# Attention block on one core: inverse root first on GpSimd, affine step on VectorE, renumbered PSUM banks, and the first batch's feed-forward work inside the last two attention iterations

## The chip, the cores and the metric

The kernel runs on 1 core of one Trainium2 chip. The metric is device time in microseconds (us) for one launch; lower is better. Four engines compute, each with an instruction list of its own that it works through in order: TensorE (PE: matrix products and transposes), VectorE (DVE), ScalarE (ACT) and GpSimd (POOL). SyncE (SP) only issues transfers. Engines meet through semaphores: an instruction that waits holds up all that is behind it in its engine's list. Products are written to PSUM banks, which ACT and DVE read.

## The reference

16 batches (`NB`) of 256 tokens with 256 features go through a conditioned RMS norm and one transformer layer with 16 heads of 16:

```python
xn = x * rsqrt(mean(x * x) + 1e-6) * rms_weight
x = xn * (1.0 + scale) + shift            # rows of emb(cond)
h = layer_norm(x) * (1.0 + scale1) + shift1
q, k, v = heads(h @ wq + bq), heads(h @ wk + bk), heads(h @ wv + bv)
q, k = rotary(q), rotary(k)
x = x + softmax(q @ k.T / 4, masked) @ v @ wo + bo
h = layer_norm(x) * (1.0 + scale2) + shift2
return x + gelu(h @ ff_w1 + ff_b1) @ ff_w2 + ff_b2
```

All arithmetic is float32; the large products split each operand into an upper and a lower part and use three passes (`mm3`).

## The kernel before

Two loops follow each other. `pipeline` runs an attention `iteration(b)` for b = -3 to 15, and b = 4 to 11 stand in a hardware loop. `feed_forward` then runs `ff_iteration(n)` for n = 1 to 16. Each engine's list is written out by hand, so the order of the calls in the five `iteration` functions is the schedule.

In iteration b four batches are in flight. Batch b gets its scores, exponentials and mix with the values. Batch s = b+1 gets a second set of scores for the row maxima (the softmax's shift). Batch f = b+2 gets its query and key projection, rotary step and transposition into stacks. Batch l = b+3 gets both norms.

- PE: `attend(p)`, p = 0 to 7, is `scores(b, p)` into bank s2 and `scores_for_max(s, p)` into bank s1, four matmuls each; the text calls them S_p and M_p. S_p waits until exp p-1 has read s2, M_p until maximum p-1 has read s1. Between them stand `mix` (`po`; four per batch), `stack` (transposes of `tok`), `maxima_t`, `rows_ab`, `project_qk`, `project_v`, `project_out` (`wo`) and `x_t` (transposes of the normalised rows `xh`).
- ACT: eight exponentials (L573), `mix_out` (L585, `po` to `oT`), stack copies (L596), `hi` (L605, L606), squares of x for the RMS norm (L664), and the affine step of the first layer norm (L710, at the end of the iteration, from PSUM to `hf`).
- DVE: eight maxima (L817), the upper part of hT (L853), `invert` (L837: the reciprocal of the softmax's sums), the scaling of x by `rin` (L865, L870), `rotate` (L826, L828), `val` (L887), layer-norm statistics and `xh` (L911), `residual` (L844).
- POOL: the lower part of hT (L433), `add_bo` (L441), `scale_mixed` (L406), `inverse_rms` (L420, L423: `rin`), `add` (L457: query and key after the rotary step), `lower` (L493, L494: `tok`), `rstd` (L501, L504).
- SP: `put_mixed` sends the mixed rows and the softmax's sums after each second `mix_out`. `invert` on DVE waits for those sums (`sums_in`).

The three banks mb0 to mb2 are shared by 16 uses per iteration, listed in `USES`: the bank of each use and the semaphore that frees it. `bank_free` makes PE wait for the use before it in the same bank.

The feed-forward of batch n is `ff1` (`w1`, 4 blocks of 12 matmuls), GELU on ACT, its upper and lower part (`g_upper` L950 on DVE, `g_lower` L534 on POOL), and `ff2` (`w2`, 4 blocks). `ff_iteration(n)` interleaves ff1(n) with ff2(n-1). The second layer norm of batch n+1 (`norm2`, `rstd2`, `x2_t`, `affine2`, `h2_upper`, `h2_lower`) stands in ff_iteration(n). For batches 0 and 1 it stands in and behind iteration 15, which also holds ff1(0, 0) and ff1(0, 1); ff1(0, 2), ff1(0, 3) and the four `gelu(0, i)` stand behind iteration 15. `project_out` of batches 14 and 15 stands in ff_iteration 1 and 2.

Of the kernel before, what the change touches and what calls it, by code (L numbers as in the profile page):

```python
# [33 lines left out]
P = 128  # L34
# [32 lines left out]
def build(nc, x_in, cond, cond_t, mask, wproj_t, rows48, vecs, bias_row, rope, ident_in,  # L67
          wqkv_in, wo_in, ada1_in, ada2_in, w1_in, w2_in, out):
    with ExitStack() as ctx:
# [193 lines left out]
        x2_bank0 = s1[:, 0].rearrange("p t n -> p (t n)")  # L263
# [18 lines left out]
        def _(sp):  # L282
# [65 lines left out]
            def iteration(b, par, hb):  # L348
                put_mixed(b - 1, 1 - par, 1)
# [34 lines left out]
        def _(pool):  # L384
# [29 lines left out]
            def iteration(b, par, hb):  # L414
# [13 lines left out]
                if first(b):  # L428
                    inverse_rms()
# [137 lines left out]
        def _(act):  # L567
# [64 lines left out]
            def gelu(n, i):  # L632

                if live(n):
                    wait(act, f1_done, 4 * n + i + 1)
                    wait(act, g_ready, 4 * (n - 1) + i + 1)
                    for u in range(2):
                        m = 2 * i + u
                        a = nc.scalar.activation(g_f[i][:, u, :], ff_bank(m), ACT.Gelu, bias=vec[:, V_F1 + m:V_F1 + m + 1])  # L639
                    a.then_inc(gelued, 1)  # L640

            def ff_iteration(n, par, hn):
                gelu(n, 0)
                gelu(n, 1)
                affine2(n + 1, mb[1])
# [5 lines left out]
            def iteration(b, par, hb):  # L651
# [3 lines left out]
                exp(b, 0)  # L655
                mix_out(b - 1, 1 - par, 3)
                stack(s, 1 - par, 1, 0)
                exp(b, 1)
                stack(s, 1 - par, 1, 1)
                if live(l):  # L660
                    wait(act, x_loaded[1 - par], (hb + 2 + par) * 16)
                    wait(act, rin_ready, l)
                    for t in range(NT):
                        q = nc.scalar.activation(sq_junk[:, t, :], X[:, bass.ds(l * NT + t, 1), :].rearrange("p o n -> p (o n)"),  # L664
# [628 lines left out]
```

## Time and profile before

| | |
|---|---|
| median of 3 runs (lowest to highest) | 618.12 us (618.04 to 618.26) |
| the profiled execution's own time | 619.01 us |
| its span, first to last instruction | 617.2 us |
| mean granted TensorE clock | 0.958 of full speed |
| busy: PE, weight loads, DVE, ACT, POOL | 553.4, 452.8, 402.1, 375.2, 361.1 us |
| chain that ended last, by engine | PE 75%, ACT 7%, DVE 6%, issue 6%, POOL 4%, DMA 1% |

The profile shows one execution. A row of its timeline gives the start, the duration, the engine, the line of the code, what is written and read, and in brackets how long the engine was idle before and what ended that wait. Matmuls overlap, so the distance from one start to the next tells more than a duration.

### The profile page before, as it was taken

How to read it: one execution, taken by the hardware profiler on the slowest of the kernel's cores; microseconds unless marked ns; L12 is line 12 of the kernel's file. 1: busy time of each engine (PE TensorE's matmuls, PEld its weight loads, DVE VectorE, ACT ScalarE, POOL GpSimd, SP SyncE). 2: the span in 40 equal slices, each digit the busy share in tenths (PEclk: the TensorE clock that was granted, in tenths of full speed). 3: DMA queues.
4: the chain of work that ended last, by engine and by line, in shares of the span. 5: the costliest groups of instructions: out<-in, count | busy, mean ns of one | idle time of the engine just before them, and what ended most of it. 6: DMA issues, size and time to landing. Idle time of an engine off the chain costs nothing.

```text
span 617.2 us, 15256 instructions
## 1 busy us (share of the span) xinstructions
PE 553.4 (90%) x5469; PEld 452.8 (73%) x5469; DVE 402.1 (65%) x684; ACT 375.2 (61%) x698; POOL 361.1 (59%) x451
## 2 busy tenths in 40 slices
PE   4458899899999999999999998786999999999997
PEld 4236666676677667667766765466999999999997
DVE  6566787788778778777877865524434565665541
ACT  5133677888897888889788877543343343333331
POOL 3363655557555755755575562326777777767764
PEclk9985699999999999999999998876999999999999
DMA  8300011122112112211211211111000000000011
GB/s 272 122 1 1 3 37 54 56 82 79 53 59 72 58 48 80 78 48 58 71 53 54 72 56 43 48 55 53 19 18 19 35 17 17 22 29 17 17 36 35
DMA packets 34894, 31.55 MB, mean 51 GB/s; under 512 B 7266, under 2 KB 33522, under 8 KB 34852
## 3 DMA queue, kind: packets, MB, share of 16 engines
q1 hardware_dynamic: 34852, 30.99, 15.5%
q8 instruction: 26, 0.43, 0.3%
q14 instruction: 16, 0.13, 0.1%
HBM read 17.61 MB, written 12.85 MB: 49 GB/s over the span
## 4 chain that ended last, share of the span: by engine, by line
PE 75%; ACT 7%; DVE 6%; issue 6%; POOL 4%; DMA 1%; SPq 0%; DVEq 0%; ACTq 0%; POOLq 0%
PE mb L984 32%; PE s L984 25%; PE po L984 10%; ACT prob L573 4%; PE mb L1073 3%; ACT stk L596 2%; PE mb L1083 2%; DVE nmax L817 2%; POOL qk L457 1%; PE mb L1138 1%; DMA prob<-in_ada 1%; DVE rot L828 1%; PE mb L1187 1%; DVE rot L826 1%; POOL tok L494 1%
## 5 line engine op out<-in xcount | busy, mean ns | idle before, releaser
L817 DVE TENSOR_REDUCE nmax<-s 128x4 f32<-128x1024 f32 x128 | 156.0, 1219 | 43.8 <-PE s L984 43.7
L573 ACT ACTIVATE prob<-s 128x1024 f32<-128x1024 f32 x128 | 132.5, 1035 | 26.7 <-PE s L984 26.2
L984 PE MATMUL s<-stk 64*128 64x256 f32 x1024 | 107.3, 319 | 15.7 <-ACT prob L573 12.0
L984 PE MATMUL s<-hT,tok 128*128 128x256 f32 x768 | 106.9, 290 | 3.2 <-ACT qk L639 3.2
L984 PEld LDWEIGHTS s<-stk 64*128 64x128 f32 x1024 | 74.6, 194 | 43.5 <-issue 16.0
L984 PE MATMUL mb<-w,stk 128*128 128x256 f32 x768 | 101.9, 282 | 2.1 <-POOL stk L534 2.1
L984 PEld LDWEIGHTS s<-hT,tok 128*128 128x128 f32 x768 | 99.3, 196 | 4.4 <-issue 4.4
L984 PEld LDWEIGHTS mb<-w,stk 128*128 128x128 f32 x768 | 96.2, 190 | 2.6 <-POOL stk L534 2.6
L984 PE MATMUL mb<-wqkv,hT 128*128 128x512 f32 (+1 forms) x384 | 80.2, 351 | 0.0
L596 ACT CAST stk<-mb 128x512 fp32r<-128x512 f32 x128 | 69.2, 597 | 17.4 <-PE mb L1073 16.6
L984 PE MATMUL po<-prob,val 128*32 128x256 f32 x1024 | 70.7, 395 | 0.0
L984 PEld LDWEIGHTS mb<-wqkv,hT 128*128 128x128 f32 x384 | 60.0, 192 | 9.2 <-issue 0.4
L639 ACT ACTIVATE qk<-s,vec 128x256 f32<-128x256 f32 x64 | 26.8, 473 | 63.8 <-PE s L984 63.8
L433 POOL TENSOR_TENSOR hT<-hf,hT 128x512 fp32r<-128x512 f32 x16 | 20.4, 1277 | 75.8 <-DVE hT L853 75.8
L457 POOL TENSOR_TENSOR qk<-rot 128x512 f32<-128x512 f32 x32 | 43.1, 1346 | 36.2 <-DVE rot L828 36.2
L950 DVE CAST stk<-rot 128x512 fp32r<-128x512 f32 x32 | 35.1, 1100 | 37.1 <-ACT rot L639 37.1
L534 POOL TENSOR_TENSOR stk<-qk,stk 128x512 fp32r<-128x512 f32 x32 | 41.5, 1299 | 27.1 <-DVE stk L950 27.1
L639 ACT ACTIVATE rot<-s,vec 128x256 f32<-128x256 f32 x64 | 26.8, 475 | 36.2 <-PE s L984 36.2
L534 POOL TENSOR_TENSOR stk<-rot,stk 128x512 fp32r<-128x512 f32 x32 | 41.4, 1295 | 11.3 <-DVE stk L950 11.3
L1073 PE MATMUL mb<-ident,tok 64*128 64x64 f32 x896 | 44.9, 239 | 0.0
L984 PEld LDWEIGHTS po<-prob,val 128*32 128x32 f32 x1024 | 27.1, 111 | 20.6 <-issue 1.9
L605 ACT CAST tok<-qk 128x512 fp32r<-128x512 f32 x32 | 19.8, 620 | 34.2 <-POOL qk L457 33.6
(137 smaller groups left out, 821.1 us busy)
## 6 DMA issues: line engine op xcount, KB each, us to landing
mixed<-oT SPq DMA_DIRECT2D x32, 256.0 KB, 2.2
X<-in_x SPq DMA_DIRECT2D x16, 256.0 KB, 3.5
on<-mixed SPq DMA_DIRECT2D x32, 128.0 KB
rbc<-rsums SPq DMA_DIRECT2D x32, 128.0 KB
out<-rot SPq DMA_DIRECT2D x16, 256.0 KB, 2.1
prob<-in_ada SPq DMA_DIRECT2D x2, 512.0 KB, 5.8
oT<-in_w SPq DMA_DIRECT2D x1, 1024.0 KB, 9.3
w_raw<-in_w SPq DMA_DIRECT2D x1, 1024.0 KB, 7.3
```

What stands on the lines that cost most here:

```text
L433: g.tensor_tensor(hT[:, par, 1], hf[:], hT[:, par, 0].bitcast(F32), ALU.subtract).then_inc(hT_ready, 1)
L457: g.tensor_tensor(qk[:, t, :], rot[:, t, 0, :], rot[:, t, 1, :], ALU.add).then_inc(summed, 1)
L534: g.tensor_tensor(g_l[:, par, m, :], g_f[i], g_h[:, par, m, :].bitcast(F32), ALU.subtract).then_inc(g_ready, 1)
L573: nc.scalar.activation(prob[:, (p // 2) % 2, 2 * (p % 2):2 * (p % 2) + 2].rearrange("p j t n -> p (j t n)"), s2[:].rearrange("p j t n -> p ...
L596: nc.scalar.copy(stk[:, :, par, 4 * u:4 * u + 4, c:c + STK], src).then_inc(stk_ready[u], 1)
L605: nc.scalar.copy(slots[:, 0, :, 1:3, :], src[:, 0].to_broadcast([P, NH, 2, HD]))
L639: a = nc.scalar.activation(g_f[i][:, u, :], ff_bank(m), ACT.Gelu, bias=vec[:, V_F1 + m:V_F1 + m + 1])
L817: v.tensor_reduce(dst[:, 8 * u:8 * u + 2, :, i:i + 1], s1[:], AX.X, ALU.max, negate=True).then_inc(maxed, 1)
L950: v.tensor_copy(g_h[:, par, 2 * i:2 * i + 2, :], g_f[i]).then_inc(g_hi, 1)
L984: return nc.tensor.matmul(o, lhs, rhs, start=start, stop=stop, skip_group_check=True)
L1073: a = nc.tensor.transpose(bank(halves[h])[:, c:c + STK], src[r, 4 * u + i, :].bitcast(F32), ident[r, r])
L1083: a = nc.tensor.transpose(bank(k)[:, t * P:(t + 1) * P], nmax[:, u, t, :], ident[:])
```

## The change

Attention loop, all iterations:

1. `inverse_rms` stands at the head of POOL's list, and `add_bo` at the end of it in all iterations. The squares on ACT are for batch b+4, one iteration earlier, in a function `square`.
2. The affine step of the first layer norm runs on DVE, between maximum 0 and maximum 1, ahead of the upper part of hT. ACT has none.
3. `mix(b-1, 3)` on PE stands behind M_1, no longer behind M_0. On ACT, `mix_out(b-1, 3)` stands behind exp 1 and the first pair of stack copies, and that pair is split around exp 1.
4. `USES` gives other banks to the 16 uses, and SP loads x at the head of its iteration.

Last iterations:

5. `norm2(0)` and `x2_t(0)` stand in iteration 14, `norm2(1)` and `norm2(2)` with their normalisation in iteration 15.
6. All of ff1(0) and all four `gelu(0, i)` stand in iteration 15. ff1(0) uses bank s1 alone, each half twice. `project_out(13)` writes to mb2.

```diff
-        USES = [(0, 1, by(stk_ready[1], 4, 1)), (1, 1, by(stk_ready[1], 4, 2)),
-                (2, 1, by(stk_ready[1], 4, 3)), (0, 1, by(stk_ready[1], 4, 4)),
...
+        USES = [(0, 1, by(stk_ready[1], 4, 1)), (2, 1, by(stk_ready[1], 4, 2)),
+                (1, 1, by(stk_ready[1], 4, 3)), (0, 1, by(stk_ready[1], 4, 4)),
...
-                if first(b):
-                    inverse_rms()
+                inverse_rms()
                 if live(f):
 
                     wait(pool, h_hi, f + 1)
...
-                if last(b):
+                if last(b + 1):
                     rstd2(0)
+                if last(b):
+                    h2_lower(0, 0)
+                    rstd2(1)
                 scale_mixed(b - 2)
-                if not first(b):
-                    inverse_rms()
...
+                add_bo()
+                if last(b):
+                    g_lower(0, 0, 0)
+                    g_lower(0, 0, 1)
+                    h2_lower(1, 1)
+                    rstd2(2)
+                    g_lower(0, 0, 2)
+                    g_lower(0, 0, 3)
...
             pipeline(pool, iteration)
-            h2_lower(1, 1)
             scale_mixed(NB - 2)
-            g_lower(0, 0, 0)
             on_lower(NB - 2)
-            g_lower(0, 0, 1)
+            h2_lower(2, 0)
             scale_mixed(NB - 1)
-            g_lower(0, 0, 2)
-            g_lower(0, 0, 3)
...
+            def square(n, loaded, count):
+
+                if live(n):
+                    wait(act, loaded, count)
+                    wait(act, rin_ready, n)
...
                 exp(b, 0)
+                if last(b):
+                    maxima_row(b, 1)
+                    affine2(0, mb[1])
+                stack(s, 1 - par, 1, 0, 0)
+                exp(b, 1)
+                stack(s, 1 - par, 1, 0, 1)
                 mix_out(b - 1, 1 - par, 3)
-                stack(s, 1 - par, 1, 0)
-                exp(b, 1)
                 stack(s, 1 - par, 1, 1)
...
                 exp(b, 4)
                 maxima_row(s, 0)
+                if last(b):
+                    gelu(0, 0)
+                    gelu(0, 1)
...
                 if last(b):
-                    act.wait_ge(summed, 2 * NB)
-                    act.wait_ge(tok_ready, 2 * NB)
-                if live(l):
-                    wait(act, xt_done, l + 1)
-                    wait(act, hT_ready, l)
-                    for k in range(KD):
-                        a = nc.scalar.activation(hf[:, k, :], bank(U_XT)[:, k * SEQ:(k + 1) * SEQ], ACT.Identity,
-                                                 bias=aff[:, 1, k, bass.ds(l, 1)], scale=aff[:, 0, k, bass.ds(l, 1)])
-                    a.then_inc(h_f, 1)
+                    gelu(0, 3)
...
             mix_out(NB - 1, 1, 3)
             on_upper(NB - 2)
-            gelu(0, 0)
-            gelu(0, 1)
-            gelu(0, 2)
-            gelu(0, 3)
+            affine2(2, mb[1])
...
                 maxima(s, 0)
                 if live(f):
+                    wait(dve, xt_done, f + 1)
+                    wait(dve, hT_ready, f)
+                    for k in range(KD):
+                        a = v.tensor_scalar(hf[:, k, :], bank(U_XT)[:, k * SEQ:(k + 1) * SEQ], aff[:, 0, k, bass.ds(f, 1)],
+                                            aff[:, 1, k, bass.ds(f, 1)], ALU.mult, ALU.add)
+                    a.then_inc(h_f, 1)
+                maxima(s, 1)
+                if live(f):
...
-                if last(b):
+                if last(b + 1):
                     norm2(0)
-                maxima(s, 1)
+                if last(b):
+                    h2_upper(0, 0)
+                    norm2(1)
                 maxima(s, 2)
...
-                    if p == 0:
+                    if p == 1:
                         mix(b - 1, odd, 3)
-                    elif p % 2 == 0:
+                    elif p and p % 2 == 0:
                         mix(b, par, p // 2 - 1)
...
+                if last(b):
+                    pe.wait_ge(pool_setup, 4)
+                    ff1(0, 0, 0)
                 rows_ab(b, l)
                 project_qk(b, f, par, 0)
                 attend(3)
+                if last(b):
+                    ff1(0, 0, 1)
...
             mix(NB - 1, 1, 3)
-            ff1(0, 0, 2)
-            ff1(0, 0, 3)
+            x2_t(2, mb[1])
             feed_forward(pe, ff_iteration)
```

On DVE the head of iteration 12 (the first behind the hardware loop) read before, from maximum 0 (L817) to the scaling of x (L865):

```order
L817 TENSOR_REDUCE nmax<-s 128x2x2
L853 CAST hT<-hf 128x512
L817 TENSOR_REDUCE nmax<-s 128x2x2 x2
L837 RECIPROCAL rsum<-sums 128x32
L865 SCALAR_TENSOR_TENSOR X<-X,rin,mb 128x256 x2
```

and reads now (L823 is the maximum, L859 the affine step, L867 the upper part of hT, L843 `invert`, L881 the scaling):

```order
L823 TENSOR_REDUCE nmax<-s 128x2x2
L859 TENSOR_SCALAR hf<-mb,aff 128x256 x2
L823 TENSOR_REDUCE nmax<-s 128x2x2
L867 CAST hT<-hf 128x512
L823 TENSOR_REDUCE nmax<-s 128x2x2
L843 RECIPROCAL rsum<-sums 128x32
L881 SCALAR_TENSOR_TENSOR X<-X,rin,mb 128x256 x2
```

The affine step is new on DVE, and the upper part of hT has moved behind maximum 1; `invert` still stands ahead of the scaling.

On ACT the head of the same iteration read before, from exp 0 (L573) over `mix_out(11, 3)` (L585) to exp 2, with the affine step (L710) of the iteration ahead of it:

```order
L710 ACTIVATE hf<-mb,aff 128x256 x2
L573 ACTIVATE prob<-s 128x1024
L585 COPY oT<-po 128x256
L596 CAST stk<-mb 128x2x4x64 x2
L573 ACTIVATE prob<-s 128x1024
L596 CAST stk<-mb 128x2x4x64 x2
```

and reads now (L567 exp, L590 stack copies, L579 `mix_out`):

```order
L567 ACTIVATE prob<-s 128x1024
L590 CAST stk<-mb 128x2x4x64
L567 ACTIVATE prob<-s 128x1024
L590 CAST stk<-mb 128x2x4x64
L579 COPY oT<-po 128x256
L590 CAST stk<-mb 128x2x4x64 x2
```

The affine step is gone, and `mix_out(b-1, 3)` has moved behind exp 1 and two stack copies.

On ACT the second half of iteration 15 now reads, from exp 4 to the last `mix_out` (L645 GELU, L634 the affine step of the second norm); before, no GELU and no table load stood there, and the only load of a GELU table stood behind the last exponential:

```order
L567 ACTIVATE prob<-s 128x1024
L645 ACT_TABLE_LOAD
L645 ACTIVATE qk<-s,vec 128x256 x4
L567 ACT_TABLE_LOAD
L567 ACTIVATE prob<-s 128x1024
L579 COPY oT<-po 128x256
L634 ACTIVATE hf<-mb,aff 128x256 x2
L567 ACTIVATE prob<-s 128x1024
L645 ACT_TABLE_LOAD
L645 ACTIVATE rot<-s,vec 128x256 x2
L567 ACT_TABLE_LOAD
L567 ACTIVATE prob<-s 128x1024
```

Behind these rows stand `mix_out`, one more table load and the last GELU; there are five such loads where there was one.

## Rows read from the trace of the kernel before

**Rows 1.** Stages: length, busy time (instructions) per engine, granted clock, DMA share, GB/s.

```profile
199.90:221.50 21.60, 20.34 (x242) 14.76 (x241) 16.96 (x28) 18.16 (x33) 13.01 (x19) 1.00 0.20 63
...
371.50:391.90 20.40, 16.54 (x188) 11.38 (x188) 11.41 (x11) 14.55 (x22) 6.40 (x5) 0.92 0.17 55
391.90:421.50 29.60, 21.43 (x183) 14.79 (x183) 7.41 (x21) 15.38 (x24) 8.05 (x9) 0.83 0.17 55
421.50:440.80 19.30, 17.18 (x113) 16.92 (x114) 10.01 (x17) 6.87 (x17) 15.26 (x14) 0.73 0.06 18
...
440.80:617.20 176.40, 173.06 (x1458) 172.67 (x1456) 91.48 (x178) 60.42 (x138) 122.40 (x113) 1.00 0.07 24
```

**Rows 2.** Timeline of PE over one turn of the attention loop.

```profile
215.68 0.30 PE L984 MATMUL mb<-ident_r,tok 64*128 64x64 f32 x2 [0.36 <-POOL tok L494]
...
216.26 1.00 PE L984 MATMUL s<-stk 64*128 64x256 f32 x8
...
221.49 0.73 PE L984 MATMUL s<-stk 64*128 64x256 f32 x8
222.16 1.07 PE L984 MATMUL po<-prob,val 128*32 128x256 f32 x16
...
223.75 0.72 PE L984 MATMUL s<-stk 64*128 64x256 f32 x8
...
226.03 0.74 PE L984 MATMUL s<-stk 64*128 64x256 f32 x8 [0.55 <-ACT prob L573]
...
243.06 0.74 PE L984 MATMUL s<-stk 64*128 64x256 f32 x8
```

**Rows 3.** Timeline of DVE over the same turn.

```profile
207.38 0.87 DVE L865 SCALAR_TENSOR_TENSOR X<-X,rin,mb 128x256 f32 x2 [0.66 <-POOL rin L423]
...
222.27 1.23 DVE L817 TENSOR_REDUCE nmax<-s 128x4 f32<-128x1024 f32 x1 [0.28 <-PE s L984]
223.41 0.42 DVE L853 CAST hT<-hf 128x512 fp32r<-128x512 f32 x1
...
227.95 0.34 DVE L837 RECIPROCAL rsum<-sums 128x32 f32<-128x32 f32 x1
```

**Rows 4.** Timeline of ACT over the same turn.

```profile
221.75 1.02 ACT L710 ACTIVATE hf<-mb,aff 128x256 f32<-128x256 f32 x2 [0.47 <-PE mb L1138]
222.66 1.02 ACT L573 ACTIVATE prob<-s 128x1024 f32<-128x1024 f32 x1
223.56 0.38 ACT L585 COPY oT<-po 128x256 f32<-128x256 f32 x1
```

**Rows 5.** Timelines of ACT and DVE at the two `invert` that waited for the sums.

```profile
393.48 0.37 ACT L585 COPY oT<-po 128x256 f32<-128x256 f32 x1
...
415.39 0.37 ACT L585 COPY oT<-po 128x256 f32<-128x256 f32 x1
...
397.52 0.35 DVE L837 RECIPROCAL rsum<-sums 128x32 f32<-128x32 f32 x1 [1.05 <-DMA sums<-oT]
...
418.43 0.35 DVE L837 RECIPROCAL rsum<-sums 128x32 f32<-128x32 f32 x1 [2.47 <-DMA sums<-oT]
```

**Rows 6.** Timelines of DVE and POOL: `xh`, with and without work of POOL beside it.

```profile
68.52 1.60 DVE L911 TENSOR_SCALAR xh<-X,mv,rstd 128x256 f32<-128x256 f32 x2
...
218.86 0.73 DVE L911 TENSOR_SCALAR xh<-X,mv,rstd 128x256 f32 x2
...
394.80 1.67 DVE L940 TENSOR_SCALAR xh<-X,mv,rstd 128x256 f32<-128x256 f32 x2 [1.09 <-POOL rstd L521]
...
68.37 1.28 POOL L441 TENSOR_TENSOR X<-X,bias_sb 128x512 f32<-128x512 f32 x1
```

**Rows 7.** Timeline of ACT at the change from exponential to GELU.

```profile
418.62 0.62 ACT L614 CAST onT<-onf 128x512 fp32r<-128x512 f32 x1 [2.85 <-POOL onf L406]
419.25 1.28 ACT L639 ACT_TABLE_LOAD   x1
420.55 1.57 ACT L639 ACTIVATE qk<-s,vec 128x256 f32<-128x256 f32 x4
```

**Rows 8.** Windows of 0.2 us; the two that hold the sums' last bytes.

```profile
226.20:226.40 0.20, 0.20 (x6) 0.20 (x8) 0.00 (x0) 0.20 (x2) 0.20 (x2) 1.00 0.07 9
...
418.00:418.20 0.20, 0.20 (x4) 0.16 (x2) 0.00 (x0) 0.00 (x0) 0.20 (x1) 1.00 0.10 14
```

More of the change, by code:

```diff
@@ L348, in iteration @@
             def iteration(b, par, hb):
+                if live(b) and live(b + 4):
+                    wait(sp, x_loaded[par], (hb + 2) * 16)
+                    load_x(b + 4, par)
                 put_mixed(b - 1, 1 - par, 1)
@@ L441, in add_bo @@
                         g.tensor_tensor(x1, x1, bias_sb[:, 0:1, :].to_broadcast([P, NT, D]), ALU.add).then_inc(bo_added, 1)
-                early = isinstance(b, int) and b < 0
-                if not early:
-                    add_bo()
+                if last(b + 1):
+                    rstd2(0)
                 if last(b):
-                    rstd2(0)
+                    h2_lower(0, 0)
+                    rstd2(1)
                 scale_mixed(b - 2)
-                if not first(b):
-                    inverse_rms()
                 def add(t):
@@ L585, in mix_out, with stack @@
                     nc.scalar.copy(oT[:, par, g, :], po[:, 0:SEQ]).then_inc(ot_ready, 1)
-            def stack(n, par, u, t):
+            def stack(n, par, u, t, half=None):
                 if live(n):
-                    for h in range(2):
+                    for h in range(2) if half is None else (half,):
                         w = 2 * t + h
@@ L644, in ff_iteration @@
                 gelu(n, 1)
-                affine2(n + 1, mb[1])
+                if not (isinstance(n, int) and n == 1):
+                    affine2(n + 1, mb[1])
                 if isinstance(n, int) and n == 1:
@@ L655, in iteration @@
                 exp(b, 0)
+                if last(b):
[4 more added lines that the diff above has]
+                stack(s, 1 - par, 1, 0, 1)
                 mix_out(b - 1, 1 - par, 3)
-                stack(s, 1 - par, 1, 0)
-                exp(b, 1)
                 stack(s, 1 - par, 1, 1)
-                if live(l):
[L661 to L664, printed above, removed]
-                                                 ACT.Square, scale=1.0 / float(np.sqrt(D)), accum_out=ss[:, t:t + 1])
-                    q.then_inc(squared, 1)
+                if last(b + 1):
+                    maxima_row(b, 1)
+                if first(b):
+                    square(0, x_loaded[0], 16)
                 if first(b):
@@ L904, in iteration @@
                 maxima(s, 6)
-                if last(b):
-                    norm2(1)
                 if live(l):
@@ L952, in ff_iteration @@
             def ff_iteration(n, par, hn):
-                norm2(n + 1)
+                if not (isinstance(n, int) and n == 1):
+                    norm2(n + 1)
                 g_upper(n, par, 0)
@@ L1166, in iteration @@
                 attend(3)
+                if last(b):
+                    ff1(0, 0, 1)
                 project_qk(b, f, par, 1)
                 attend(4)
+                if last(b):
+                    x2_t(1, mb[1])
                 maxima_t(b, s, 0)
@@ L1171, in iteration @@
                 attend(5)
+                if last(b):
+                    ff1(0, 0, 2)
                 stack(b, f, 0, 0)
                 attend(6)
+                if last(b):
+                    ff1(0, 0, 3)
                 stack(b, f, 0, 1)
                 attend(7)
-                project_out(b, b - 2)
+                project_out(b, b - 2, mb[2] if last(b) else None)
                 x_t(b, l)
-                if last(b):
-                    x2_t(1, mb[1])
+                if last(b + 1):
+                    pe.wait_ge(v_ready, NB)
+                    x2_t(0, mb[1])
             def x2_t(n, dst):
@@ L1226, in ff_iteration @@
                     ff2(n - 1, 1 - par, i // 2, i % 2)
-                    if i == 1:
+                    if i == 1 and not (isinstance(n, int) and n == 1):
                         x2_t(n + 1, mb[1])
```

99 lines of the change are left out of this document (57 added, 42 removed).

## The prediction

> **What bounds the kernel now.** Read the stages first [rows 1]. A turn of the attention loop takes 21.6 us, and PE is busy for 20.3 of it; the rest of the kernel, from ff_iteration 2 on, takes 176.4 with PE busy without a break, and the change does not touch it. Between them lie three stretches where PE is not full: iteration 14 (20.4), iteration 15 with what follows (29.6) and ff_iteration 1 (19.3). Their mean granted clock is 0.92, 0.83 and 0.73: after waits PE works in part at 1.2 GHz, half of the 2.4 GHz that the loop shows.
>
> Next, the timeline of PE in a turn [rows 2]. S_0 starts at 221.49 and the next one at 243.06: 21.57. Waits stand at S_2 (0.55, on exp 1) and at the stack of batch f (0.36, on POOL's `tok`); some 0.3 more hide inside the pair S_6, M_6 (1.00 at 216.26, where a pair without a wait takes 0.72). With like ones at the second stack, at M_4 and at restarts I estimate 2.0, so PE's own work is 19.5.
>
> Then who makes PE wait. At the head it is ACT [rows 4]: exp 0 stands behind the affine step, which fills 221.75 to 222.66, and so exp 1 and S_2 are late. In the middle it is a chain: the scaling of x on DVE starts at 207.38, after 0.66 of waiting for POOL's `rin` [rows 3]; behind it in DVE's list stand rotate 0, maximum 3 and rotate 1, then `add` and `lower` on POOL, and PE's stack starts at 215.68 [rows 2], 8.30 later.
>
> **The loop, part by part.** I count from S_0 of a turn. Old: scaling at 207.38 + 21.57 - 221.49 = 7.46, stack of batch f at 15.76, next S_0 5.81 later.
>
> *No affine step on ACT* (2). It is 0.91 from start to start. Exp 0 moves from 1.17 to what S_0 allows; S_0 and M_0 take 0.67 together [rows 2], so between 0.33 and 0.67, I take 0.55. The price is two instructions on DVE. No row shows them; the nearest are the two scalings, 0.87, and the two of `xh`, 0.73 [rows 3, 6]. I take 0.8. They stand behind maximum 0 (0.78 to 1.92 [rows 3]) and end at 2.7. Behind them wait maximum 1, 0.2 late, and the upper part of hT, 1.6 late: old at 1.92, new at 3.8. POOL's part of hT then ends at about 5.6, and PE wants it at 6.2; that cover of 0.6 hides it, and without it each further 0.1 delays the projection by 0.1. DVE is busy for 17.0 of a turn, ACT for 18.2 [rows 1]; they become 18.6 (with 0.9 from `add_bo`, below) and 17.2. Neither becomes the bound.
>
> *Mix later* (3). With mix (1.00) out of its place, PE reaches S_1 at 1.26 and waits for exp 0 until 1.6; M_1 waits for maximum 0 until 2.05. Mix then runs from 2.4 to 3.4. ACT copies it out behind exp 1 and a stack copy, at 3.6; the old copy started at 2.07 [rows 4]. S_2 starts at 4.0 instead of 4.54, with no wait left. So the head of the turn gains 0.5.
>
> *`rin` early* (1). It removes the wait of 0.66 at the scaling. But `invert` stands ahead of it, and it needs the sums that SP sends after that copy. Two rows show DVE waiting for them: 418.43 - 415.39 = 3.04 after the copy's start, and 397.52 - 393.48 = 4.04 [rows 5]. In the loop they had 227.95 - 223.56 = 4.39 and no wait shows [rows 3, 4]. The bounds are thus 3.0 and 4.4. The last bytes of a loop turn moved at 226.2 to 226.4, 2.8 after the start of the copy; in the case of 3.04 at 418.0 to 418.2, 2.7 after [rows 8]. I take 3.1. The sums are there at 3.6 + 3.1 = 6.7; maximum 2 ends at 5.9, so DVE now waits 0.8 for a transfer. `invert` takes 0.3: the scaling starts at 7.0, only 0.46 earlier than before.
>
> *Sum of a turn.* 7.0 + 8.3 = 15.3 for the stack. Behind it stood 5.81; the 0.3 inside S_6, M_6 falls away, since maximum 5 depends on the value projection, which PE reaches earlier: 5.5. The period is 20.8, a gain of 0.8. Bounds: 0.5 if that 0.3 stays; 2.0 if all waits went.
>
> *At no cost.* `add_bo` now starts as `rstd` ends, beside `xh`. In a row of the start, where it did so (68.37), `xh` took 1.60, and without it 0.73 [rows 6]: 0.9 more on DVE. `x_t` and maximum 7 stand behind it, due at about 20.1 and 20.9 and done at 19.5 and 20.6; without that cover of 0.3 up to 0.6 a turn. The banks: the stacks' copies and the affine step are done before each next use in this schedule. SP's load of x at the head has landed long before its squares.
>
> Iterations 3 to 12 gain 10 x 0.8 = 8.0, iteration 13 (no norms behind it) 0.7, iterations 0 to 2, without `project_out`, 1.5. At the start the affine step stands behind DVE's setup work and delays the first projection: 0.5 lost.
>
> **The last iterations.** In iteration 14, `norm2(0)` stands between maximum 1 and 2: 1.1 of statistics (an estimate), 1.1 of waiting for `rstd` and 1.7 of `xh` beside `scale_mixed` [rows 6]. M_3 waits for that until about 8.7 of the iteration, and PE idles for some 3 us between 5.9 and 10.4. The work at full clock would end at 19.5; half clock behind such a gap adds an estimated 1.6: 21.1 against 20.4, 0.7 lost.
>
> In iteration 15 ACT sets the pace: 8 exponentials (0.91), 4 GELU pairs (1.57 for two), two affine steps, copies, and four more table loads than before. From the end of the instruction ahead (418.62 + 0.62) to the first GELU at 420.55 a load costs 1.31 [rows 7]. Laid out from S_0: exp 2 ends at 5.3, exp 3 waits for the upper part of on, behind POOL's `rstd2(1)`, until 7.7; exp 4 ends at 10.3, two GELUs at 13.2, exp 5 at 15.4, exp 6 at 17.6, GELU 2 at 19.7, exp 7 at 22.0. PE then runs mix(15, 3) from 22.4, `x2_t(2)`, and ff1(1, 0) from 23.8; before, that was 29.6 after S_0 [rows 1]. Next is late: `project_out(14)`. POOL's `scale_mixed(14)` now stands behind `g_lower(0, 3)`, so the last GELU (24.4), g upper and lower, scale, ACT's cast and `on_lower` follow each other until 30.0, while PE is there at 28.0. With 2.0 of waiting ff_iteration 1 ends at 38.6, and `project_out(15)` waits 1.2 more behind POOL's `add_b2(0)`: 39.8 against 29.6 + 19.3 = 48.9. I take 1.5 off for half clock behind the waits: 9.1 - 1.5 = 7.6 gained.
>
> The Trainium skill (ScalarE: Activation LUTs, section What ACT_TABLE_LOAD costs) gives 1283 ns for a load and about 1380 ns more for a drain, 2.66 us for a switch. The row agrees on the load (1.28) and shows no drain on either side of it; by the page's figure the sum would be an estimated 5.4 higher.
>
> **Sum.** 617.2 + 0.5 - 1.5 - 8.0 - 0.7 + 0.7 - 7.6 = 600.6 for the span. The profiled execution's own time is 1.8 above its span and 0.9 above the median: 602.4 and **601.5 us**.
>
> **Rivals.**
> - *The sums land late.* With the 4.0 of rows 5 the scaling starts at 7.9, later than before; the period is 21.7 and the loop gains nothing: about 611. For it speaks one row of two, against it the bytes in rows 8. 14%.
> - *A switch of ACT's table costs more where an exponential follows a GELU.* Only one direction has a row. If each of the four added switches costs as much again as the load of rows 7, that is 5.2 more on ACT's path in iteration 15: 607. 8%.
> - *Better.* No half clock in iterations 14 and 15 (3.1 less), and the turn loses its wait at the stack too (0.4 each): 592 to 596. For it: PE idles in shorter pieces. 15%.
> - *Slower than before.* The sums again, further: each 0.1 of landing costs 0.1 in 12 turns. The change without any gain in the turns stands at about 611.5, at a landing of 3.9; from 4.4 on the kernel is slower, at 4.6 it takes 620.5. The bound of 4.39 holds only for the old place of the transfer; the new one stands closer behind SP's load of x. 5%, and 3% for other losses.
>
> **Chances.** The forecast has 55% and its own range 597 to 606. From 592 to 611 no more than 2 in 10 is left out. A difference under 0.2% cannot be told from no change. Faster 0.91, same 0.02, slower 0.07.
>
> **What would show it.** Right: S_0 to S_0 in the loop near 20.8; DVE idle before `invert` (L843) by about 0.8 in each turn, released by a transfer, and none on `rin` before L881; `xh` (L923) near 1.6; no wait of S_2 on an exponential, but one of S_1; five table loads of GELU and exponential, each about 1.3, without a gap; from S_0 of iteration 15 to ff1(2, 0) about 40. Wrong: DVE waiting for nothing there, or for 1.5 and more; PE waiting for hT at the projection; gaps around the loads; a granted clock in iterations 14 and 15 below 0.8.

## The result and the profile after

| | before | after |
|---|---|---|
| median | 618.19 us (4 runs, 618.04 to 618.27) | 608.17 us (4 runs, 607.84 to 609.44) |
| ratio, 95% interval | | 0.984 [0.982, 0.986] |
| span of the profiled execution | 617.2 us | 606.4 us |
| mean granted TensorE clock | 0.958 | 0.966 |

The change made the kernel 10.0 us faster; 16.7 were forecast. Cut at the starts of S_0, the two spans give this budget (gains in us; minus is a loss):

| stretch | before | after | gain | forecast |
|---|---|---|---|---|
| up to S_0 of iteration 0 | 71.22 | 72.09 | -0.87 | -0.5 |
| iterations 0 to 2 | 63.99 | 62.97 | 1.02 | 1.5 |
| iterations 3 to 12 | 215.68 | 212.29 | 3.39 | 8.0 |
| iteration 13 | 20.60 | 20.23 | 0.37 | 0.7 |
| iteration 14 | 20.42 | 21.85 | -1.43 | -0.7 |
| iteration 15 to the end | 225.29 | 216.97 | 8.32 | 7.6 |
| span | 617.20 | 606.40 | 10.80 | 16.6 |

Of the 5.8 that are missing, 4.6 are missing in the ten turns of the loop: a turn takes 21.23 on average, where 20.8 was forecast and 21.57 was the time before.

Stages of the kernel after (length, busy time per engine, granted clock, DMA share, GB/s), which answer to [rows 1]: one turn of the loop, iteration 14, iteration 15 up to ff1(1, 0), ff_iteration 1, the rest.

```profile
220.03:241.25 21.22, 20.56 (x242) 14.93 (x241) 18.72 (x30) 17.38 (x31) 13.12 (x19) 1.00 0.20 64
...
367.58:389.43 21.85, 17.70 (x192) 12.10 (x192) 14.31 (x19) 14.60 (x22) 8.53 (x8) 0.92 0.16 51
389.43:413.84 24.41, 18.27 (x184) 13.02 (x183) 8.72 (x22) 20.94 (x30) 10.64 (x11) 1.00 0.15 46
413.84:428.17 14.33, 13.04 (x111) 12.87 (x110) 4.00 (x7) 5.36 (x14) 7.93 (x7) 1.00 0.18 58
428.17:606.40 178.23, 173.35 (x1458) 172.78 (x1456) 91.99 (x179) 60.99 (x140) 126.31 (x115) 1.00 0.07 24
```

The granted clock is full in iteration 15 and in ff_iteration 1, where it had been 0.83 and 0.73. In iteration 14 it is 0.92, as before. Timeline of PE in iteration 14 of the kernel after, at S_3, at M_3 with S_4, at M_4, at the mix behind it and at S_6 with M_6:

```profile
374.44 0.50 PE L1003 MATMUL s<-stk 64*128 64x256 f32 x4 [0.56 <-ACT prob L567]
376.37 0.74 PE L1003 MATMUL s<-stk 64*128 64x256 f32 x8 [1.43 <-DVE nmax L823]
378.29 0.50 PE L1003 MATMUL s<-stk 64*128 64x256 f32 x4 [1.18 <-DVE nmax L823]
378.72 1.93 PE L1003 MATMUL po<-prob,val 128*32 128x256 f32 x16
...
384.68 0.94 PE L1003 MATMUL s<-stk 64*128 64x256 f32 x8 [0.88 <-ACT prob L567]
```

The mix takes 1.93 there and 1.07 in the loop [rows 2]: that is the half clock behind the waits.

Timeline of PE over one turn of the kernel after (turns of 21.2 and 21.3 alternate; this is one of 21.33), to be read against [rows 2]:

```profile
283.79 0.75 PE L1003 MATMUL s<-stk 64*128 64x256 f32 x8
...
285.50 0.98 PE L1003 MATMUL s<-stk 64*128 64x256 f32 x8
...
288.00 0.71 PE L1003 MATMUL s<-stk 64*128 64x256 f32 x8
...
294.35 1.16 PE L1003 MATMUL s<-stk 64*128 64x256 f32 x8
...
296.63 1.66 PE L1003 MATMUL mb<-wqkv,hT 128*128 128x256 f32 x12
...
299.33 0.30 PE L1003 MATMUL mb<-ident_r,tok 64*128 64x64 f32 x2 [0.37 <-POOL tok L489]
...
299.91 0.99 PE L1003 MATMUL s<-stk 64*128 64x256 f32 x8
...
305.12 0.75 PE L1003 MATMUL s<-stk 64*128 64x256 f32 x8
```

S_1 starts 1.71 after S_0 (forecast 1.6) and S_2 at 4.21 (4.0) without the wait of 0.55 that it had. The stack of batch f starts at 15.54 (15.3), and from there to the next S_0 it is 5.79, not 5.5. The pair S_4, M_4 takes 1.16 and S_6, M_6 0.99, where a pair without a wait takes about 0.72: waits are still inside both. The value projection starts at 12.84 after S_0. In the kernel before it started at 13.07, as the timeline of PE for the turn of [rows 2] shows:

```profile
234.56 1.66 PE L984 MATMUL mb<-wqkv,hT 128*128 128x256 f32 x12
```

Timeline of DVE over the same turn, against [rows 3]:

```profile
290.71 0.35 DVE L843 RECIPROCAL rsum<-sums 128x32 f32<-128x32 f32 x1 [0.73 <-DMA sums<-oT]
291.02 0.87 DVE L881 SCALAR_TENSOR_TENSOR X<-X,rin,mb 128x256 f32 x2
...
293.73 1.22 DVE L823 TENSOR_REDUCE nmax<-s 128x4 f32<-128x1024 f32 x1
...
298.52 0.69 DVE L901 TENSOR_TENSOR val<-mb,mask_f 128x512 f32<-128x512 f32 x1 [1.24 <-PE mb L1003]
299.13 1.22 DVE L823 TENSOR_REDUCE nmax<-s 128x4 f32<-128x1024 f32 x1
...
302.50 1.69 DVE L923 TENSOR_SCALAR xh<-X,mv,rstd 128x256 f32 x2
```

`invert` now waits 0.73 for the sums' transfer, and no wait for `rin` is left: the new wait stands where the prediction put it. The scaling starts at 7.23 after S_0, against 7.46 before.

Timeline of ACT at the head of the same turn, against [rows 4], exp 0 and the copy of the mixed rows:

```profile
284.42 1.03 ACT L567 ACTIVATE prob<-s 128x1024 f32<-128x1024 f32 x1 [0.84 <-PE s L1003]
...
287.55 0.37 ACT L579 COPY oT<-po 128x256 f32<-128x256 f32 x1
```

Exp 0 starts at 0.63 after S_0 (forecast 0.55, before 1.17) and the copy at 3.76 (3.6).

### The profile page after: what moved, and what is told of

Read it like the earlier page. It is cut to its first block, busy times and chain, and to the rows that moved or that the text cites. A ratio compares the mean times of both kernels' runs of the same rounds, so it can differ in the third digit from the quotient of the medians.

```text
span 606.4 us, 15242 instructions
## 1 busy us (share of the span) xinstructions
PE 549.7 (91%) x5469; PEld 448.0 (74%) x5469; DVE 425.1 (70%) x716; ACT 367.9 (61%) x670; POOL 362.8 (60%) x451
## 4 chain that ended last, share of the span: by engine, by line
PE 58%; DVE 16%; issue 10%; POOL 6%; ACT 4%; DMA 3%; SPq 2%; DVEq 1%; ACTq 0%; POOLq 0%
PE mb L1003 27%; PE s L1003 21%; DVE nmax L823 7%; PE po L1003 6%; DMA sums<-oT 2%; PE mb L1092 2%; DVE xh L923 1%; DVE rot L834 1%; ACT prob L567 1%; PE mb L1102 1%; POOL qk L452 1%; DMA prob<-in_ada 1%; PE mb L1218 1%; DVE bn L911 1%; POOL tok L488 1%
## 5 line engine op out<-in xcount | busy, mean ns | idle before, releaser
L823 DVE TENSOR_REDUCE nmax<-s 128x4 f32<-128x1024 f32 x128 | 155.8, 1217 | 16.7 <-PE s L1003 15.9
L567 ACT ACTIVATE prob<-s 128x1024 f32<-128x1024 f32 x128 | 132.1, 1032 | 32.2 <-PE s L1003 31.5
L1003 PE MATMUL s<-stk 64*128 64x256 f32 x1024 | 110.0, 319 | 11.0 <-ACT prob L567 4.4
L1003 PE MATMUL s<-hT,tok 128*128 128x256 f32 x768 | 104.0, 285 | 1.4 <-ACT qk L645 1.4
L1003 PE MATMUL mb<-w,stk 128*128 128x256 f32 x768 | 100.5, 280 | 0.0
L1003 PEld LDWEIGHTS s<-hT,tok 128*128 128x128 f32 x768 | 96.4, 190 | 2.5 <-ACT qk L645 1.6
L590 ACT CAST stk<-mb 128x512 fp32r<-128x512 f32 x128 | 70.3, 590 | 22.6 <-PE mb L1092 21.6
L1003 PE MATMUL po<-prob,val 128*32 128x256 f32 x1024 | 69.4, 389 | 1.8 <-ACT oT L579 1.8
L971 DVE CAST stk<-rot 128x512 fp32r<-128x512 f32 x32 | 32.5, 1018 | 43.5 <-ACT rot L645 43.5
L645 ACT ACTIVATE qk<-s,vec 128x256 f32<-128x256 f32 x64 | 26.7, 473 | 55.6 <-PE s L1003 55.6
L645 ACT ACTIVATE rot<-s,vec 128x256 f32<-128x256 f32 x64 | 26.8, 473 | 34.2 <-PE s L1003 33.6
```

The costliest lines, as they stand in the source:

```text
L567: nc.scalar.activation(prob[:, (p // 2) % 2, 2 * (p % 2):2 * (p % 2) + 2].rearrange("p j t n -> p (j t n)"), s2[:].rearrange("p j t n -> p ...
L590: nc.scalar.copy(stk[:, :, par, 4 * u:4 * u + 4, c:c + STK], src).then_inc(stk_ready[u], 1)
L645: a = nc.scalar.activation(g_f[i][:, u, :], ff_bank(n, m), ACT.Gelu, bias=vec[:, V_F1 + m:V_F1 + m + 1])
L823: v.tensor_reduce(dst[:, 8 * u:8 * u + 2, :, i:i + 1], s1[:], AX.X, ALU.max, negate=True).then_inc(maxed, 1)
L971: v.tensor_copy(g_h[:, par, 2 * i:2 * i + 2, :], g_f[i]).then_inc(g_hi, 1)
L1003: return nc.tensor.matmul(o, lhs, rhs, start=start, stop=stop, skip_group_check=True)
```

## The experiments

All are edits of the kernel after. "Period" is the mean distance of S_0 over iterations 3 to 12: 21.23 in the kernel after. Times before were 618.15, 618.23 and 618.35 us in the three groups of runs.

**1. `invert` off the chain.** On DVE:

```diff
                 maxima(s, 2)
-                invert(b - 1)
                 ab = bank(U_AB)[:].rearrange("p (ab o n) -> p ab o n", ab=2, o=1)
...
                 rotate(f, 1)
+                invert(b - 1)
```

> invert stands behind the second rotate on VectorE and no longer ahead of the scaling. Chain theory (the turn of 21.22 us hangs on VectorE from the sums' transfer over invert, scaling, rotate and maximum 3 to the stack of batch f, and the value projection hangs on the same chain, since M_4 waits for maximum 3): the scaling starts at about 6.6 us after S_0 instead of 7.1, behind the row product that it reads, rotate 0 at 8.1 behind the first query-and-key product; the whole tail of the turn moves up by 0.3 to 0.4, period about 20.9, time about 604. Rival, the turn is already at what TensorE's list and the exponentials allow: period 21.2, time 608. Second rival, the reciprocals' transfer that SyncE now issues 2 us later holds up the transfers behind it: TensorE waits at S_0 for the row of maxima or VectorE longer than before at invert, time above 608.

Measured: 604.36 us, ratio 0.979 [0.977, 0.981], period 20.86. Timeline of DVE in one turn (S_0 at 280.56):

```profile
287.32 0.87 DVE L880 SCALAR_TENSOR_TENSOR X<-X,rin,mb 128x256 f32 x2 [0.57 <-PE mb L1003]
...
294.88 0.69 DVE L901 TENSOR_TENSOR val<-mb,mask_f 128x512 f32<-128x512 f32 x1 [0.93 <-PE mb L1003]
```

Timeline of PE in the same turn, at S_4, the stack of batch f and S_6:

```profile
291.12 0.74 PE L1003 MATMUL s<-stk 64*128 64x256 f32 x8
...
295.78 0.30 PE L1003 MATMUL mb<-ident_r,tok 64*128 64x64 f32 x2 [0.47 <-POOL tok L489]
...
296.37 0.89 PE L1003 MATMUL s<-stk 64*128 64x256 f32 x8
```

The scaling starts at 6.76 instead of 7.23 and now waits for PE's row product. S_4, M_4 takes 0.74 instead of 1.16, so M_4 no longer waits for maximum 3; the value rows come 0.41 earlier (14.32 against 14.73), the stack 0.32, and this turn is 0.41 shorter (20.92). The value projection did hang on the chain over M_4: with M_4's wait gone it moves up with the scaling. The rivals fall.

**2. `mix(b-1, 3)` back behind M_0, its copy behind exp 0.** On PE and ACT:

```diff
-                    if p == 1:
+                    if p == 0:
                         mix(b - 1, odd, 3)
...
-                stack(s, 1 - par, 1, 0, 0)
+                mix_out(b - 1, 1 - par, 3)
+                stack(s, 1 - par, 1, 0)
                 exp(b, 1)
-                stack(s, 1 - par, 1, 0, 1)
-                mix_out(b - 1, 1 - par, 3)
```

> mix(b-1, 3) stands behind M_0 again and its copy on ScalarE behind exp 0, as before the change; all else as changed. Chain theory: the sums are asked for about 1.9 us earlier and VectorE no longer waits for them, the scaling starts at about 6.4, the stack at 14.8 instead of 15.3, period 20.8 to 20.9, time about 604. Rival, the step of the prediction by which the later mix gains 0.5 at the head of the turn: S_2 falls back from 4.1 to about 4.5 after S_0, the chain gains nothing since maximum 2 comes later by as much, period 21.2 to 21.4, time 608 to 610.

Measured: 611.84 us, ratio 0.990 [0.988, 0.991], period 21.33. Timeline of PE in one turn (S_0 at 285.81), at S_2:

```profile
290.45 0.74 PE L1002 MATMUL s<-stk 64*128 64x256 f32 x8 [0.64 <-ACT prob L567]
```

Timeline of DVE, `invert` and the scaling behind it:

```profile
292.37 0.34 DVE L842 RECIPROCAL rsum<-sums 128x32 f32<-128x32 f32 x1
293.02 0.87 DVE L880 SCALAR_TENSOR_TENSOR X<-X,rin,mb 128x256 f32 x2 [0.31 <-PE mb L1002]
```

DVE waits for no sums, and yet the scaling stands at 7.21: S_2 has fallen back to 4.64, behind an exp 1 that waits for the copy and a pair of stack copies on ACT, and maximum 2 and the row product come that much later. So the rival holds: the later mix, with its copy and the split pair of stack copies (the run takes back all three), gains 0.43 at the head, near the 0.5 of the prediction. In the kernel after the chain gets none of it, since `invert` waits there for the later sums; 0.10 is left in the period. The theory of 604 had left out ACT's copies ahead of exp 1. Of the 4.4 us between the two spans (610.8 and 606.4), the ten turns account for 1.0, iterations 13 and 14 for 1.7, and the start up to S_0 of iteration 3 for 1.4. The granted clock in iteration 14 was 0.85 in this execution and 0.92 in that of the kernel after, so part of that is the clock.

**3. `add_bo` ahead of the inverse root.** On POOL:

```diff
+                add_bo()
                 if live(l):
                     wait(pool, mv_ready, l + 1)
...
                     g.tensor_tensor(rstd[:], var2[:], neg_half[:], ALU.pow).then_inc(rstd_ready, 1)
-                add_bo()
```

> add_bo stands ahead of the inverse root rstd on GpSimd, so that it runs beside the statistics and not beside xh. Theory that the cover is used up: xh falls from 1.69 to 0.73 us, maximum 7 comes 0.9 earlier, M_0 loses a wait of 0.1 and the stack behind it 0.1 for the residual: period 21.1, 1 to 2 us less, 606.5. Rival, the step of the prediction that maximum 7 and x_t cover it: period 21.2, 608. Second rival, the inverse root comes later behind add_bo and xh starts that much later: no gain or 1 us more.

Measured: 610.08 us (608.16 to 610.72), ratio 0.986 [0.984, 0.987], period 21.19. DVE's `xh` is back at 0.73:

```profile
304.21 0.73 DVE L923 TENSOR_SCALAR xh<-X,mv,rstd 128x256 f32 x2
```

Timeline of PE, S_1 and M_1 in a turn with S_0 at 285.45:

```profile
287.16 0.97 PE L1003 MATMUL s<-stk 64*128 64x256 f32 x8 [0.32 <-ACT prob L567]
```

The 0.96 us that DVE gets back are worth 0.04 in a turn: S_1 still starts 1.71 after S_0, since it then waits for exp 0. The prediction had costed the contention at nothing, and the loop agrees. The median is nevertheless 1.9 above that of the kernel after. In the profiled execution iteration 0 took 1.9 longer and iteration 14 0.9 longer, both at a lower granted clock than in the kernel after (0.50 against 0.76 from 72 to 78 us, 0.85 against 0.92 in iteration 14); whether the edit has a part in that is not shown.

**4. The affine step back on ACT.** Taken from DVE and put behind the last `mix_out` of ACT's iteration:

```diff
                 mix_out(b, par, 2)
+                if live(l):
+                    wait(act, xt_done, l + 1)
+                    wait(act, hT_ready, l)
...
+                        a = nc.scalar.activation(hf[:, k, :], bank(U_XT)[:, k * SEQ:(k + 1) * SEQ], ACT.Identity,
...
+                    a.then_inc(h_f, 1)
```

> The affine step of the first layer norm stands on ScalarE again, behind the last mix_out of the iteration, and not on VectorE; all else as changed. Theory (the step of the prediction that exp 0 stood behind it): exp 0 starts at about 1.0 after S_0 instead of 0.54, S_1, S_2 and the sums come 0.46 later with it, period about 21.7, time about 614. Rival, VectorE's relief of 0.9 gives it back, or the head had spare time: period 21.2, time 608.

Measured: 612.78 us, ratio 0.991 [0.989, 0.993], period 21.77. ACT in one turn (S_0 at 263.50):

```profile
263.82 1.02 ACT L725 ACTIVATE hf<-mb,aff 128x256 f32<-128x256 f32 x2 [0.53 <-PE mb L1159]
264.74 1.02 ACT L567 ACTIVATE prob<-s 128x1024 f32<-128x1024 f32 x1
```

Exp 0 starts at 1.24 instead of 0.63 (the 0.54 of the expectation holds only in iterations 3 and 12), and the period is 0.54 longer. The head of the turn has no spare time on ACT; DVE's 0.9 do not give it back. The period is also longer than before the change (21.57): the scaling stands at 7.66 and later in iterations 5 to 11, where it stood at 7.46 to 7.54 before. Without the move of the affine step the other edits of the loop together would thus have cost 0.20 in a turn; the gain of the loop hangs on that move.

**5. No table loads in iteration 15.**

```diff
-                        a = nc.scalar.activation(g_f[i][:, u, :], ff_bank(n, m), ACT.Gelu, bias=vec[:, V_F1 + m:V_F1 + m + 1])
+                        a = nc.scalar.activation(g_f[i][:, u, :], ff_bank(n, m),
+                                                 ACT.Exp if isinstance(n, int) and n == 0 else ACT.Gelu, bias=vec[:, V_F1 + m:V_F1 + m + 1])
```

> The four GELU steps of batch 0 compute an exponential instead (batch 0's output is not the reference's), so that iteration 15 has none of the four table loads between exponentials, and one load remains, at the GELU of batch 1. ScalarE sets the pace of iteration 15 (the prediction's layout): the loads' 4 x 1.3 come off, from S_0 of iteration 15 to ff1(1, 0) 24.4 falls to about 19.3, time about 603. Rival, the loads lie beside waits for TensorE: 24.4 falls by less than 2, time 606.5 to 608.

Measured: 603.29 us, ratio 0.976 [0.974, 0.978]. From S_0 of iteration 15 to ff1(1, 0) it takes 19.74 instead of 24.41, and to the end 211.85 instead of 216.97: 5.12 less. ACT in the kernel after, from exp 4 to exp 5:

```profile
400.22 1.28 ACT L645 ACT_TABLE_LOAD   x1
401.52 1.57 ACT L645 ACTIVATE qk<-s,vec 128x256 f32<-128x256 f32 x4
403.11 1.28 ACT L567 ACT_TABLE_LOAD   x1
404.40 1.02 ACT L567 ACTIVATE prob<-s 128x1024 f32<-128x1024 f32 x1
```

Four loads of 1.28 are 5.12, and to the end that much comes back: 4.67 by ff1(1, 0), where exp 7 waits 0.82 for PE in the kernel of this run, and 0.40 at `project_out(14)`, whose wait falls from 1.29 to 0.89. The exponentials in the GELUs' place take as long as those did (1.56 and 1.57 for two pairs). The loads cost the same in both directions, and no gap stands around them. The rivals (hidden, or dearer in one direction) fall. The figure of about 1380 ns more for a drain (the Trainium skill, ScalarE: Activation LUTs, What ACT_TABLE_LOAD costs) is not seen at any of these switches; the 1283 ns for the load are.

**6. GpSimd's tail in another order.** `scale_mixed(14)` and `on_lower(14)` go into iteration 15 ahead of `g_lower(0, 2)` and `g_lower(0, 3)`, ACT's `on_upper(14)` ahead of `gelu(0, 3)`, and `add_b2(0)` ahead of `scale_mixed(15)`:

```diff
                     rstd2(2)
+                    scale_mixed(NB - 2)
                     g_lower(0, 0, 2)
+                    on_lower(NB - 2)
                     g_lower(0, 0, 3)
...
-            scale_mixed(NB - 2)
-            on_lower(NB - 2)
             h2_lower(2, 0)
+            add_b2(0)
             scale_mixed(NB - 1)
```

> GpSimd's scale_mixed(14) stands ahead of g_lower(0, 2) and on_lower(14) ahead of g_lower(0, 3), ScalarE's on_upper(14) ahead of gelu(0, 3), and add_b2(0) ahead of scale_mixed(15). Theory (the prediction's steps by which project_out(14) waits for GpSimd behind g_lower(0, 3), and project_out(15) behind add_b2(0)): both waits of TensorE, 1.3 and 1.5 us, go; time about 605.5, and TensorE's clock in that stretch does not fall. Rival, the wait only moves to the next thing behind scale_mixed(15), whose reciprocals land at 425: 1.3 less or nothing, time 607 to 608.

Measured: 607.23 us, ratio 0.982 [0.979, 0.984]. Timeline of PE at `project_out(14)` and `project_out(15)` in the kernel after:

```profile
419.66 1.60 PE L1003 MATMUL mb<-wo,onT 128*128 128x256 f32 x12 [1.29 <-POOL onT L410]
...
434.14 1.65 PE L1003 MATMUL mb<-wo,onT 128*128 128x256 f32 x12 [1.50 <-issue]
```

For the second the view names no releaser. In the kernel of this run neither waits, and its timeline of PE shows one new wait, between them:

```profile
419.78 1.58 PE L1005 MATMUL mb<-wo,onT 128*128 128x256 f32 x12
...
430.55 1.65 PE L1005 MATMUL mb<-w,stk 128*128 128x256 f32 x12 [0.62 <-POOL stk L532]
...
433.48 1.58 PE L1005 MATMUL mb<-wo,onT 128*128 128x256 f32 x12
```

From S_0 of iteration 15 to the end it takes 214.60 instead of 216.97: 2.37 of the two waits' 2.79 come back. The steps on these waits hold; the profiled execution as a whole shows less, because iteration 0 took 22.83 in it and 20.66 in that of the kernel after.

**7. `norm2(0)` split in iteration 14**, its `xh` behind maximum 4:

```diff
-                    norm2(0)
+                    norm2(0, 0)
...
                 maxima(s, 2)
...
                 maxima(s, 4)
+                if last(b + 1):
+                    norm2(0, 1)
```

> In iteration 14 the statistics of norm2(0) stay between maximum 1 and 2, and its normalisation stands behind maximum 4, where VectorE waits 3.1 us for the value projection. Theory (the prediction's step that norm2(0) holds up maximum 2 and with it M_3): maximum 2 comes 2.5 us earlier, iteration 14 takes about 20.2 instead of 21.85, time about 606.5. Rival, ScalarE's copies of w1 or TensorE at half clock set iteration 14: within 0.5 of 21.85, time 608.

Measured: 609.68 us, ratio 0.986 [0.984, 0.989]; iteration 14 took 22.33, more than the 21.85 of the kernel after. Timeline of DVE, `xh`:

```profile
379.27 4.16 DVE L964 TENSOR_SCALAR xh<-X,mv,rstd 128x256 f32<-128x256 f32 x2
```

Timeline of POOL, the lower parts of w1:

```profile
378.49 4.79 POOL L473 TENSOR_TENSOR tok<-w_raw,tok 128x1024 fp32r<-128x1024 f32 x2 [0.86 <-ACT tok L701]
```

Timeline of PE, M_6:

```profile
385.22 0.50 PE L1006 MATMUL s<-stk 64*128 64x256 f32 x4 [2.29 <-DVE nmax L823]
```

Maximum 2 did come earlier, 5.34 after S_0 instead of 7.53, and M_3 did not wait. But `xh` took 4.16 and ended 0.15 behind POOL's two lower parts of w1 (378.49 + 4.79 = 383.28); the value rows, maximum 5 and M_6 (2.29 of waiting) were late for it. Theory and rival both missed that.

**8. The same with `xh` behind maximum 3**, ahead of POOL's work:

```diff
                 maxima(s, 3)
+                if last(b + 1):
+                    norm2(0, 1)
```

> As the split norm2(0), but its normalisation stands behind maximum 3 and not behind maximum 4, so that it ends before GpSimd starts its 4.8 us of work on w1. Theory (beside GpSimd's work xh took 4.16 us where two take 0.73 alone, and so the value rows and M_6 were late): xh takes 0.7 to 1.1, M_6 does not wait, iteration 14 takes about 20.2 instead of 22.3 there and 21.85 in the changed kernel; time about 606.5. Rival, the place behind maximum 3 holds up maximum 4 and the value rows as much: iteration 14 at 21.5 and more, time 608.

Measured: 605.49 us, ratio 0.980 [0.977, 0.982]. Timeline of DVE, `xh`:

```profile
377.16 0.81 DVE L964 TENSOR_SCALAR xh<-X,mv,rstd 128x256 f32<-128x256 f32 x2
```

Iteration 14 as a window, with columns as above:

```profile
368.37:387.03 18.66, 15.88 (x192) 11.18 (x192) 13.54 (x19) 14.60 (x22) 8.49 (x8) 1.00 0.19 60
```

Iteration 14 takes 18.66: 3.19 less than in the kernel after, 1.76 less than before the change, and 1.54 better than expected. The granted clock stays at 1.00, and that is worth as much: from the mix behind M_4 to S_5, stretches without a wait, it takes 2.79 here (377.87 to 380.66) and 4.33 in the kernel after (378.72 to 383.05), 1.54 more.

**9 and 10. Together.** First edits 1, 6 and 7; this was expected before the result of 7 was known, and so has its fault:

> invert behind the second rotate, the new order of GpSimd's tail, and the split norm2(0), all three. If their waits lie one behind the other, the gains add up: 608.2 less 3.8, 2.7 and 1.6, about 600. If one gives back what another takes, 602 and more.

Measured: 602.95 us, ratio 0.977 [0.974, 0.980]: period 20.86, iteration 15 to the end 215.23, and iterations 13 and 14 at 42.64 against 42.08. Then edits 1, 6 and 8, and ACT's affine step for batches 0 and 1:

> invert behind the second rotate, the new order of GpSimd's tail, the split norm2(0) with xh behind maximum 3, and the affine step of batches 0 and 1 alone on ScalarE. Gains that add up: 608.2 less 3.8, 2.4, 1.6 and about 2 at the start (the run with the affine step on ScalarE reached S_0 of iteration 0 at 69.4, not 72.1): 598 to 599. If the start is set by something else: 600 to 601.

Measured: **598.56 us** (597.80 to 600.96), ratio 0.970 [0.967, 0.972], below both kernels. Of the gain of about 2 at the start 0.39 came: S_0 of iteration 0 stands at 71.70 (72.09 in the kernel after). The sum was met because iterations 13 and 14 gave 3.2 (38.87 against 42.08) and not 1.6. The period is 20.86, iteration 15 to the end 215.09.

## Why the prediction was right, and where it was off

The time moved the way that was forecast, by the mechanism named, and 608.17 lies inside the wider range of 592 to 611. But it lies above the forecast's own range of 597 to 606, and nearer to the times of two rivals (607 and 611) than to 601.5; that neither rival's mechanism was at work is shown by the waits and the runs, not by the time. The gain was 10.0 and not 16.7. Step by step:

- *The new wait.* That DVE would wait for a transfer at `invert`, in place of the wait for `rin`: right. From the start of ACT's copy, at 287.55 in the turn shown, to `invert` at 290.71 it takes 3.16, against 3.1, and the wait is 0.73 against 0.8.
- *The failed step*, a size: "the 0.3 inside S_6, M_6 falls away, since maximum 5 depends on the value projection, which PE reaches earlier: 5.5". PE reaches it only 0.23 earlier (12.84 against 13.07), and the scaling too starts 0.23 earlier (7.23 against 7.46). M_4 stands ahead of the projection in PE's list and waits for maximum 3, which stands in DVE's list behind the scaling and rotate 0. Projection, value rows and maximum 5 thus moved with the same chain as the stack; the wait inside S_6, M_6 stayed (the pair takes 0.99), and from the stack to the next S_0 it is still 5.8 to 5.9. Experiment 1 shows the tie: with the scaling 0.47 earlier, M_4's wait went and the value rows came 0.41 earlier. The other 0.1 to 0.2 of a turn are in the scaling, 7.1 to 7.2 instead of 7.0, mostly because the copy starts at 3.76 (3.65 in the other kind of turn) and not at 3.6. Together a turn is 0.43 over the forecast's 20.8. The 4.6 missing in ten turns hold 0.3 more, because the forecast rounded its gain of 0.77 up to 0.8. The lower bound in the text, a gain of 0.5 if that 0.3 stays, was missed too: 0.34 was measured.
- *Mix later, affine off ACT.* Experiment 2 gives 0.43 at the head for the first (0.5 predicted), of which 0.10 is left in the period behind the late sums; experiment 4 gives 0.54 in a turn for the second, without which the loop would have lost.
- *`xh` beside `add_bo`.* 1.69, and hidden: 0.04 in a turn by experiment 3.
- *Iteration 14* lost 1.43 and not 0.7. PE's idling of some 3 us was foreseen (0.56, 1.43 and 1.18 at S_3, M_3 and M_4 make 3.2), and so was the half clock behind it, estimated at 1.6: by experiment 8 it cost 1.54. Without it iteration 14 would have taken 20.31, where the layout has 19.5; it has none of the 0.88 that S_6 waits for exp 5.
- *Iteration 15.* From exp 4 on the kernel runs 0.5 to 0.6 behind the layout: ff1(1, 0) starts at 24.4 against 23.8. `project_out(14)` waits 1.29 and not 2.0, so that ff_iteration 1 ends at 38.74 against 38.6; `project_out(15)` waits 1.50 and not 1.2. The 1.5 taken off for half clock were not needed, since the clock there is full; without them the forecast would have been 9.1, with 8.3 measured.
- *Rivals.* The sums were there 3.16 after the copy's start and not 4.0, so the first rival was not at work. Experiment 5 refutes a dearer table switch. The better case wanted full clock in iteration 14, which the kernel after does not have (0.92) and that of experiment 8 has. The sum of the fourth rival does not close: a landing 0.7 behind 3.9 is 8.4 in 12 turns, which makes 619.9 and not 620.5.
- *The start* lost 0.87, but seven kernels that are alike up to there reached S_0 of iteration 0 between 71.5 and 73.2, so that its term of 0.5 can't be judged. The one with ACT's affine step everywhere stood at 69.4, the one with it for batches 0 and 1 at 71.70; what makes the difference stays open.
- *Not tested.* No run takes back the early inverse root, the new banks or the move of the first batch's GELUs by itself. That the wait for `rin` is gone, and that iteration 15 and what follows gained 8.3, is read from the profiles before and after.

## What to carry to other kernels

When a chain is moved, follow every engine's list, in order, from the chain's last link back: a wait that seems to depend on other work moves along if any instruction ahead of that work waits for the chain. Where a moved step makes a transfer late, look whether the instruction that waits for it can stand further down its list; here that was worth more in the ten turns (3.7 us) than the whole change (3.4). And before an instruction is put into an idle stretch of one engine, look at what its neighbour does in that stretch.

## What the hardware showed that was not expected

- DVE's `xh` does not slow down beside POOL's tensor-tensor work, it stands still until that ends: 0.73 alone, 1.69 beside 1.28 of POOL, 4.16 beside 4.79, ending 0.15 behind it. Of the trace's single instructions, each half of `xh` that began beside such work ended 0.15 behind it: at 303.86 behind 303.71 in the kernel after, at 381.05 behind 380.90 and 383.43 behind 383.28 in that of experiment 7, at 377.64 behind 377.49 in that of experiment 8. The Trainium skill (SBUF — State Buffer, section Who interferes with whom) has the shared port pair of the two as an exclusive lock and no split of bandwidth; the trace agrees.
- Two kernels with the same list on PE in iteration 0 went through it at different clocks. Windows of 66 to 72 and 72 to 78 us, the kernel after:

```profile
66.00:72.00 6.00, 3.81 (x44) 3.13 (x44) 5.96 (x11) 2.88 (x6) 5.66 (x10) 0.67 0.20 48
72.00:78.00 6.00, 5.66 (x73) 4.42 (x72) 4.50 (x7) 4.71 (x7) 0.97 (x1) 0.76 0.00 0
```

The kernel of experiment 6:

```profile
66.00:72.00 6.00, 3.91 (x48) 3.09 (x50) 5.49 (x11) 2.19 (x5) 4.99 (x9) 0.85 0.13 46
72.00:78.00 6.00, 5.90 (x68) 4.78 (x68) 4.49 (x6) 4.89 (x7) 1.49 (x4) 0.50 0.01 3
```

PE was busy for 3.8 to 3.9 us in the first window of both. In windows of 1 us the granted clock is 0.50, which is 1.2 GHz, in each from 69 to 74 us in the kernel after, and in each from 71 to 80 us in that of experiment 6. Iteration 0 took 20.66 and 22.83. Nothing in the edit of experiment 6 touches that stretch, and the five executions of its kernel had mean clocks of 0.963 to 0.977, so the difference can be one of the execution; what decided it no run here shows. A difference of two us between kernels has thus to be looked for by stretches before it is put down to an edit.
